# An eight-expert attention layer: opening reordered, a third values buffer, and row-maxima moves issued by ScalarE

### Which function is being tuned?

```
h = relu(layernorm(x @ rW1.T + rb1) * ln_g + ln_b)
probs = softmax(h @ rW2.T + rb2)            # 8 experts, top 2 kept and renormalised
for each expert:                            # qW, kW, vW, oW of 256 x 256, 16 heads of 16
    q, k, v = x @ qw.T + qb, x @ kw.T + kb, x @ vw.T + vb
    p = softmax(q k^T * scale)              # over all 512 tokens of the sequence
    out += ((p v) @ ow.T + ob) * gate       # gate is 0 where the expert wasn't picked
```

### What does the change do?

The opening list is put in another order. The values of tile n+2 instead of n+1 are projected in round n; the values of the first eight tiles go round three buffers instead of two, and the third lies in the room of a weight (`k1`) of the last layer, whose load is put off until that buffer is free. The moves of the row maxima are issued by ScalarE behind its copy instead of by SyncE. The low half of an expert's weights (GpSimd) gets a step of its own, `split_low`. Three key splits of the opening are on VectorE instead of one, and GpSimd's splits of tile 2 wait for the split maxima of tile 0. Gates, bias, the gather and query projection of tile 2, and a load of weights have other places.

```diff
@@ round_plan
-             4: [("max_split", n + 1, 0), ("project_v", n + 1, 0), ("project_v", n + 1, 1), ("values_taken", n + 1),
+             4: [("max_split", n + 1, 0), ("project_v", n + 2, 0), ("project_v", n + 2, 1), ("values_taken", n + 2),
                  ("save_y", n - 2), ("load_q", n + 4)],
-             5: [("select", n + 3), ("gather_k", n + 3, 0), ("split_w", n + 3), ("save_v", n + 1), ("load_kv", n + 5)],
+             5: [("select", n + 3), ("gather_k", n + 3, 0), ("split_w", n + 3), ("split_low", n + 3), ("save_v", n + 2), ("load_kv", n + 5)],
@@ START, behind the routing steps
-START += [("split_k", 0, 1), ("move_k_low", 0), ("ranks", 0), ("project_v", 1, 0), ("select", 0), ("gather", 0), ("gathered", 0),
-          ("select", 1), ("project_v", 1, 1), ("project_q", 0), ("q_taken", 0), ("move_q_high", 0), ("values_taken", 1), ("split_q", 0), ("split_w", 2),
-          ("move_q_low", 0), ("move_k_high", 1), ("save_k", 0), ("split_k", 1, 0), ("split_k", 1, 1),
-          ("gates_made", 0), ("gather", 1), ("gathered", 1), ("project_q", 1),
-          ("q_taken", 1), ("split_q", 1), ("move_q_high", 1), ("move_k_low", 1), ("move_q_low", 1), ("load_q", 2),
-          ("select", 2)]
-ON_VECTOR = [(1, 0)]
+START += [("split_w", 2), ("ranks", 0), ("project_v", 1, 0), ("select", 0), ("split_k", 0, 1), ("move_k_low", 0), ("move_k_high", 1),
+          ("gather", 0), ("gathered", 0), ("select", 1), ("project_q", 0), ("load_q", 2), ("q_taken", 0), ("move_q_high", 0),
+          ("project_v", 1, 1), ("gather", 1), ("gathered", 1), ("project_q", 1), ("values_taken", 1),
+          ("split_k", 1, 0), ("split_k", 1, 1), ("split_q", 0), ("split_low", 2), ("move_q_low", 0), ("save_k", 0), ("move_k_low", 1),
+          ("gates_made", 0), ("q_taken", 1), ("move_q_high", 1), ("split_q", 1), ("move_q_low", 1), ("select", 2)]
+ON_VECTOR = [(0, 1), (1, 0), (1, 1)]
 BEHIND = {
-    ("move_max", 0, 0): [("move_k_high", 2), ("save_v", 0), ("save_k", 1)],
+    ("move_max", 0, 0): [("move_k_high", 2), ("load_kv", 4), ("save_v", 0), ("save_k", 1)],
...
-    ("maxima", 0, 5): [("gates", 0), ("gates_kept", 0)],
-    ("maxima", 0, 7): [("bias", 0), ("bias_added", 0)],
+    ("maxima", 0, 4): [("project_v", 2, 0)],
+    ("maxima", 0, 5): [("project_v", 2, 1), ("values_taken", 2)],
+    ("maxima", 0, 7): [("gates", 0), ("gates_kept", 0)],
+    ("maxima", 1, 0): [("gather", 2), ("gathered", 2)],
+    ("maxima", 1, 2): [("project_q", 2), ("q_taken", 2), ("move_q_high", 2), ("split_q", 2)],
+    ("maxima", 1, 4): [("bias", 0), ("bias_added", 0)],
+    ("maxima", E - 1, 4): [("load_signs", 0)],
...
-QK_DEEP, V_DEEP = 3, 2
+QK_DEEP = 3
+V_BUFFER = [m % 3 for m in range(E)] + [m % 2 for m in range(E, M)]
+V_BEFORE = [max((k for k in range(m) if V_BUFFER[k] == V_BUFFER[m]), default=None) for m in range(M)]
...
-        values = [sc.sb(f"values{i}", [P, V_WIDTH]) for i in range(V_DEEP)]
+        values = [sc.sb(f"values{i}", [P, V_WIDTH]) for i in range(2)]
+        values.append(signs.words[1][:].rearrange("p k n -> p (k n)").bitcast(F32))
@@ SyncE
-            def move_max(r, m, c):
-                r.wait(max_taken, two_count(m, c))
-                sp.dma_start(qs[m % QK_DEEP][SPLIT_ROWS:MAX_ROWS, c * HC:(c + 1) * HC, :], nm[c][:]).then_inc(max_moved[c], 16)
...
+            def load_signs(r, _):
+                last = max(m for m in range(E) if V_BUFFER[m] == 2)
+                r.wait(summed, step_count(last, STEPS - 1))
+                r.wait(v_saved, v_saved_count(last))
+                signs.load_second(sp)
@@ ScalarE
+            def move_max(r, m, c):
+                if m >= QK_DEEP:
+                    r.wait(scores, step_count(m - QK_DEEP, STEPS - 1))
+                r.wait(max_taken, two_count(m, c))
+                act.dma_start(qs[m % QK_DEEP][SPLIT_ROWS:MAX_ROWS, c * HC:(c + 1) * HC, :], nm[c][:]).then_inc(max_moved[c], 16)
@@ GpSimd
             def split_k(r, m, c):
                 if (m, c) not in ON_VECTOR:
-                    if (m, c) == (0, 1):
-                        pool.wait_ge(masked, 1)
                     if (m, c) == (2, 0):
                         r.wait(k_low, two_count(1, 1))
+                    if m == 2:
+                        r.wait(max_split, two_count(0, c))
```

More of the change, by code:

```diff
@@ L812, in round_plan @@
     return plan
-STATIC = ("project", "project_taken", "split_k", "move_k_high", "move_k_low", "save_k", "project_v", "values_taken", "save_v", "save_y", "split_w", "load_kv")
+STATIC = ("project", "project_taken", "split_k", "move_k_high", "move_k_low", "save_k", "project_v", "values_taken", "save_v", "save_y", "split_w", "split_low", "load_kv")
 LATE = ("gather_k", "gather_v", "scatter", "added_up", "slots")
@@ L1075, in value_columns @@
             start = 2 * (k * D + h * DH)
-            return values[m % V_DEEP][:, start:start + 2 * DH]
+            return values[V_BUFFER[m]][:, start:start + 2 * DH]
         def split_parts(r, does, steps, raw, parts, low_sem):
@@ L1127, in save_v @@
                 r.wait(v_saved, v_saved_count(m - 1))
-                if m < V_DEEP:
+                if V_BEFORE[m] is None:
                     r.wait(v_ones, m + 1)
-                sp.dma_start(v_kept[m * P:(m + 1) * P, :], values[m % V_DEEP][:]).then_inc(v_saved, 16)
+                sp.dma_start(v_kept[m * P:(m + 1) * P, :], values[V_BUFFER[m]][:]).then_inc(v_saved, 16)
             def save_y(r, m):
@@ L1173, in _ @@
             Rounds(sp, {"move_k_high": move_k_high, "move_k_low": move_k_low,
-                        "move_q_low": move_q_low, "move_max": move_max, "save_k": save_k, "save_v": save_v, "save_y": save_y,
-                        "move_out": move_out, "load_kv": load_kv, "load_q": load_q, "load_o": load_o, "load_w1": load_w1})
+                        "move_q_low": move_q_low, "save_k": save_k, "save_v": save_v, "save_y": save_y,
+                        "move_out": move_out, "load_kv": load_kv, "load_q": load_q, "load_o": load_o, "load_w1": load_w1, "load_signs": load_signs})
         @block.tensor
@@ L1472, in values_taken @@
                 r.wait(v_made, 2 * (m + 1))
[L1473 to L1477, removed]
+                if V_BEFORE[m] is not None:
+                    r.wait(summed, step_count(V_BEFORE[m], STEPS - 1))
+                    r.wait(v_saved, v_saved_count(V_BEFORE[m]))
+                nc.scalar.copy(values[V_BUFFER[m]][:].rearrange("p (c n a) -> p c n a", c=2, a=2)[:, :, :, 0],
                                pair_of("project_v", m, 0)).then_inc(v_taken, 1)
@@ L1509, in _ @@
             Rounds(act, {"attend": attend, "project_taken": project_taken, "values_taken": values_taken,
-                         "max_taken": max_copied, "evacuate": evacuate, "split_w": split_w, "q_taken": q_taken, "move_q_high": move_q_high, "gathered": gathered,
+                         "max_taken": max_copied, "move_max": move_max, "evacuate": evacuate, "split_w": split_w, "q_taken": q_taken, "move_q_high": move_q_high, "gathered": gathered,
                          "output_taken": output_taken, "route_norm": route_norm, "route_turn": route_turn,
@@ L1762, in _, with split_low @@
         def _(pool):
-            def split_w(r, m):
+            def split_low(r, m):
                 if m >= 2:
@@ L1811, in gather_v @@
                 r.wait(v_fetched, fetched_count(m - 1))
-                r.wait(summed, step_count(m - V_DEEP, STEPS - 1))
-                fetch(values[m % V_DEEP][:], v_kept, w_row[:, m - E:m - E + 1], v_fetched)
+                r.wait(summed, step_count(V_BEFORE[m], STEPS - 1))
+                fetch(values[V_BUFFER[m]][:], v_kept, w_row[:, m - E:m - E + 1], v_fetched)
             def load_q(r, m):
@@ L1831, in _ @@
             pool_steps = Steps(pool, pool_own)
-            Rounds(pool, {"split_w": split_w, "split_k": split_k, "split_q": split_q, "norm": norm,
+            Rounds(pool, {"split_low": split_low, "split_k": split_k, "split_q": split_q, "norm": norm,
                           "gather_k": gather_k, "gather_v": gather_v, "load_q": load_q, "load_o": load_o, "fetch_y": fetch_y})
@@ L1844, in __init__ @@
         self.signs_in = sc.sem("signs_in")
-        self.loads = [(out, io[n], self.signs_in) for out, n in zip(self.words + [self.sv], ("k0", "k1", "k2", "sv"))]
+        self.loads = [(out, io[n], self.signs_in) for out, n in ((self.words[0], "k0"), (self.words[2], "k2"), (self.sv, "sv"))]
+        self.second_words = io["k1"]
     def place(self, weights):
@@ L1854, in place_rest, with load_second @@
         self.w2 = sc.sb("w2", [P, OC, D], F32R)
+    def load_second(self, sp):
+        sp.dma_start(self.words[1][:], self.second_words).then_inc(self.signs_in, 16)
     def loaded(self, dve):
-        dve.wait_ge(self.signs_in, 16 * len(self.loads))
+        dve.wait_ge(self.signs_in, 16 * (len(self.loads) + 1))
     def make_first(self, nc):
```

### What did one profiled run look like?

How to read it: one execution, slowest core, us unless ns; L and a number is a source line. 1 busy time by engine, 2 the same in 40 slices (tenths; PEclk the granted TensorE clock), 3 DMA queues, 4 the chain that set the end, 5 groups by cost and what they waited for, 6 DMA issues and landing times. The chain is left out here.

```text
span 390.2 us, 9000 instructions; the slowest of 8 cores (375.3 to 390.2 us)
## 1 busy us (share of the span) xinstructions
PE 342.1 (88%) x3603; PEld 255.1 (65%) x3603; DVE 245.0 (63%) x457; ACT 199.3 (51%) x336; POOL 163.1 (42%) x180
## 2 busy tenths in 40 slices
PE   3979799767788899999999999995799899999996
PEld 2727588645545666766677757654465567898896
DVE  4379874627696875656666675772389845565324
ACT  2324646333166377676758574762366673545331
POOL 0048604577124629374775906250341731020335
PEclk9999999969699899999999999996699999999999
DMA  6873003777885765979478696999191611000000
GB/s 145 227 240 88 0 2 89 204 221 203 271 245 164 198 209 162 299 218 271 179 195 294 163 318 154 274 235 282 42 253 65 200 57 29 3 0 2 3 0 29
DMA packets 39045, 60.76 MB, mean 156 GB/s; under 512 B 5955, under 2 KB 23195, under 8 KB 36891
## 3 DMA queue, kind: packets, MB, share of 16 engines
q1 hardware_dynamic: 32475, 48.05, 42.9%
q0 software_dynamic: 1776, 9.96, 8.7%
q10 hardware_dynamic: 4752, 2.16, 2.3%
HBM read 24.10 MB, written 15.99 MB: 103 GB/s over the span
## 5 line engine op out<-in xcount | busy, mean ns | idle before, releaser
L1518 DVE TENSOR_REDUCE experts_nmx<-ps 128x2 f32<-128x1024 f32 x88 | 107.0, 1221 | 71.7 <-PE ps L1312 71.5
L1424 ACT ACTIVATE experts_prob<-ps 128x1024 f32<-128x1024 f32 x88 | 90.1, 1025 | 65.4 <-PE ps L1326 61.1
L1326 PE MATMUL ps<-experts_qs,experts_ks 99*128 99x128 bf16 x704 | 56.1, 224 | 6.9 <-DVE experts_nmx L1518 3.8
L1312 PE MATMUL ps<-experts_ks,experts_qs 96*128 96x512 bf16 x176 | 55.3, 398 | 7.3 <-DMA experts_qs<-experts_parts_q 4.4
L1344 PE MATMUL ps<-experts_prob,experts_values 128*32 128x128 f32 x1408 | 57.7, 282 | 0.9 <-ACT experts_prob L1424 0.5
L1326 PEld LDWEIGHTS ps<-experts_qs,experts_ks 99*128 99x128 bf16 x704 | 40.9, 99 | 25.5 <-issue 17.3
L1344 PEld LDWEIGHTS ps<-experts_prob,experts_values 128*32 128x32 f32 x1408 | 33.7, 110 | 27.5 <-issue 20.5
L126 PE MATMUL ps<-main_const 128*128 128x128 f32 x298 | 40.5, 284 | 1.2 <-PEq L975 0.6
L126 PEld LDWEIGHTS ps<-main_const 128*128 128x128 f32 x298 | 37.9, 198 | 3.5 <-issue 2.3
L1789 POOL TENSOR_TENSOR experts_nd<-experts_nd 128x128 f32<-128x128 f32 x21 | 9.6, 457 | 64.9 <-DVE experts_nd L1550 64.9
L970 POOL TENSOR_TENSOR expert_weights_w_low<-expert_weights_w_raw,expert_weights_w_high 128x1024 fp32r<-128x1024 f32 x8 | 19.8, 2476 | 31.9 <-ACT expert_weights_w_high L964 31.9
(11 more groups left out here) (298 smaller groups left out, 606.5 us busy)
## 6 DMA issues: line engine op xcount, KB each, us to landing
experts_ks<-experts_parts_k SPq DMA_DIRECT2D x48, 256.0 KB, 3.9
v_kept<-experts_values SPq DMA_DIRECT2D x8, 1024.0 KB, 7.1
k_kept<-experts_parts_k SPq DMA_DIRECT2D x8, 768.0 KB, 5.8
expert_weights_w_raw<-in_e_kv SPq DMA_DIRECT2D x8, 512.0 KB, 5.4
experts_nd<-experts_out_sb SPq DMA_DIRECT2D x44, 64.0 KB, 3.9
experts_qs<-experts_parts_q ACTq DMA_DIRECT2D x33, 64.0 KB
experts_qs<-experts_parts_q SPq DMA_DIRECT2D x33, 64.0 KB
expert_weights_wq<-in_e_q SPq DMA_DIRECT2D x8, 256.0 KB, 4.7
```

Of the source, the lines that this page charges most:

```text
L1312: last = nc.tensor.matmul(pair_of("maxima", m, a)[:, j, :], qs[m % QK_DEEP][0:SPLIT_ROWS, 2 * a + j, :], ks[m % QK_DEEP][0:SPLIT_ROWS, 2 * ...
L1326: last = nc.tensor.matmul(pair_of("attend", m, a)[:, j, p * T:(p + 1) * T], ks[m % QK_DEEP][:, HC * c + h, k * P:(k + 1) * P], qs[m % QK_D ...
L1424: nc.scalar.activation(prob[:, k, :, :].rearrange("p (j h) n -> p j (h n)", j=2), pair_of("attend", m, a), ACT.Exp, scale=DH ** -0.5).then ...
L1518: nc.vector.tensor_reduce(nmx[:, 2 * a:2 * a + 2], pair_of("maxima", m, a), AX.X, ALU.max, negate=True)\
```

### How fast was the old version?

| | before |
|---|---|
| median of 3 runs (lowest to highest) | 394.34 us (394.26 to 400.03) |
| profiled execution: its time; span of its slowest core | 392.0 us; 390.2 us |
| spans of the eight cores | 375.3 to 390.2 us |
| TensorE busy | 342.1 us (88%) |
| VectorE, ScalarE, GpSimd busy | 245.0, 199.3, 163.1 us |
| mean granted TensorE clock, by core | 0.952 to 0.986 |
| moved by transfers | 60.76 MB, mean 156 GB/s |

### Faster or slower?

The edit cost 1.4% of the run time.

The changed kernel took 398.84 us (median of 20 runs, 395.64 to 410.52), the kernel before 394.30 us (20 runs, 389.15 to 411.42). The ratio is 1.0135, 95% interval 1.0100 to 1.0171: slower by about 5.3 us, where 10 us less were forecast. In some executions of either kernel the cores of one die run at a lower granted clock and the time is longer, and the ratio leaves those out.

What follows compares the result with a forecast made beforehand. The prediction took TensorE as the limit in steady rounds, with gains only where it waits and then runs at a lower clock: 2 + 2 + 1.5 + 3 + 3 - 1.5 = 10 us, so 384 us, range 375 to 392.

Steps and rivals of the forecast that it cites:

- The query path 2 us shorter: Opening: projecting queries ahead of the values' second half and freeing GpSimd for the query split was to gain 2 us.
- 2 us for the split maxima and 1.5 us for the bias: Opening: holding tile 2's key split until the maxima are split gains 2 us; bias behind first attention steps, 1.5 us.
- 3 us back from the clock: Opening and second stretch: with TensorE's waits gone, 3 us lost to the lower granted clock was to come back.
- The values paid back later: Opening: tile 2's values, projected earlier, were to be paid back later; no term in the sum.
- 3 us late from ScalarE's own queue: Late: row-maxima moves in ScalarE's queue were to escape the wait behind large loads, worth 3 us with the clock.
- 1.5 us for 22 issues on ScalarE: Cost of 22 issues at about 0.79 us, some 17 us in all; most were to fit, so 1.5 us charged.
- The forecast's strongest way to the other side: Issues between ScalarE's exponentials delay each round by 1.6 us, over 11 rounds, giving 401 us; chance of slower 0.06.

### Why was the prediction wrong?

The main cause of the 1.35% is the order of transfers: the change puts issues and large transfers ahead of the small things that TensorE waits for next, in three places. Each alone put back took the kernel, changed otherwise, from 1.0135 of the time before to about 1.00. Putting two transfers of the opening (1 MB) behind three small query moves gave 0.9988 (0.9914 to 1.0061), putting the first two exponentials ahead of ScalarE's issue of tile 2's query moves 0.9984 (0.9934 to 1.0034), and giving the row-maxima moves back to SyncE 1.0027 (0.9987 to 1.0068). The intervals do not rank them, and they do not add: the first and the third together gave 0.9976 (0.9926 to 1.0026).

By the end of the steady rounds the cores had lost some 6 us in the mean. The order of transfers and issues makes the 1.6 us up to the first row maximum and the 2.5 us of the steady rounds: each went when its own cause was put back. The 2.0 us between, from the first row maximum to the first exponential of tile 1, answer to two edits, and the runs do not tell how much belongs to which: this stretch became 2.7 us shorter with the exponentials first, and 2.9 us shorter with the values projected as late as before, which alone brought the whole to 1.0037 (0.9983 to 1.0092) as well.

Point by point, in means of the eight cores where no core is named:

- *The query path 2 us shorter.* This step failed first. GpSimd's query split did begin 1.5 us sooner, but beside VectorE's three key splits it took 3.3 us instead of 2.0 us, and ended only 0.2 us sooner. Then its moves stood in SyncE's queue behind tile 1's high key parts (768 KB) and tile 2's query weights (256 KB), which nothing needed for another 20 us: the first scores began 3.5 us behind the last issue instead of 2.0 us. The first row maximum came 1.6 us later, not 2 us sooner. With those two transfers behind the query moves it came 2.4 us sooner than in the change, with the split as slow as before; with the weights alone behind, 0.6 us. The Trainium skill, page "DMA: Bandwidth & Descriptors", section "Two DMAs through the same engine are not ordered", says that descriptors of one queue of one transfer engine start in order; the trace agrees, with these 1.5 us. On the split, the page "SBUF — State Buffer" of the Trainium skill, section "Who interferes with whom", says that a VectorE instruction with two SBUF inputs contends with a GpSimd instruction that reads SBUF; the trace agrees, 3.3 against 2.0 us.
- *2 us for the split maxima and 1.5 us for the bias.* Both waits went, 2.20 and 1.52 us on the slowest core, and from the first row maximum to the first attention scores the cores took 20.5 us instead of 23.2 us. But from there to the first exponential of tile 1 they took 26.1 us instead of 21.3 us. The overlap with ScalarE's issues was left out: in both kernels the moves of tile 2's queries stand ahead of the first exponentials in ScalarE's order, and the change projects those queries right ahead of the first attention step: on the slowest cores the three issues, 1.91 us together, began 1.0 us behind the first attention scores instead of 0.3 us ahead of them, and TensorE waited 2.1 to 2.5 us for an exponential on every core (0.1 to 1.7 us before).
- *3 us back from the clock.* From the first row maximum to the first exponential of tile 1 the time at the lower level rose from 12.5 to 15.5 us. The forecast took the idle stretches away and did not ask where new ones arise. With the exponentials first, the wait was 0.2 to 0.4 us, this time 8.8 us, and the stretch 2.7 us shorter. That stretch also holds the values of tile 2; with the values put back alone, the time at the lower level was 11.8 us.
- *The values paid back later.* They were not. The forecast put the earlier projection at nothing in its sum. With the values put back the opening was 3.1 us shorter, and the last rounds took only 0.5 us longer for it. The round that lost its projection waits 1.4 to 3.0 us for tile 8's gathered keys instead, which no core does with the values put back: the projection had covered that wait.
- *3 us late from ScalarE's own queue.* This step failed too: the queue did not spare the move its wait. The 2.92 us that it counts, for the move of tile 7's second row maxima, stood on one core of eight, the slowest; there the move landed 12.0 us after its issue, on the others after 4.5 to 8.5 us. No core waits for it in the changed kernel, but the move lands no sooner: 5.4 us after its issue (median of the cores), 5.2 us before. With the moves issued by SyncE again it was 5.5 us, and no core waited either. So the lost wait is luck: it was that of one core in one execution, whose round took 26.4 us, where five of the other seven cores took 16.4 to 17.5 us.
- *1.5 us for 22 issues on ScalarE.* The term was too small: 2.5 us in the four steady rounds, 0.4 to 0.8 us a round, gone with the moves on SyncE again (84.9 against 87.3 us). ScalarE's 14.24 of 20 us busy said that there was room; the order said that there was none just there, since a row-maxima issue of 0.75 us, an exponential, query issues of 2.08 us and the next exponential follow each other without a gap. The forecast's strongest way to the other side named this, at 1.6 us a round; it is less than half of that.

What stays open: why the gains do not add. With the row-maxima moves on SyncE again, alone or with the small query moves first, the three issues of tile 2's query moves took 2.2 to 3.6 us instead of 1.9 us, and the wait for the first exponentials was 2.4 to 3.8 us; that this is the whole reason is not shown. The three put back together, and the exponentials first with the values as before, were not tried.

### What carries over to other kernels?

Read a reordered list as one list for each queue: for every small transfer that an engine waits for, add up the bytes that are issued ahead of it, in its own queue and in the others, and for every issue on a computing engine look at what comes next in that engine's order, not at its busy share. Before work is moved out of a round, ask what wait it had covered there. And read a wait on all cores before it is counted: the worst stall of the slowest core was its own here.

### What did the runs show of the hardware?

- A small move waited for the large ones issued ahead of it, whichever engine issued it. SyncE issues 3 MB in the opening within 4 us (key moves of 768 KB, a load of 512 KB, saves of 1,024 and 768 KB). With the row-maxima moves on SyncE, the 6 KB move right behind these landed 8.1 us after its issue (median of the cores). In the changed kernel a move of the same size, issued by ScalarE 2.6 us behind them, landed 5.3 us after its issue, 7.9 us behind the last of them; in the kernel before, where it stands ahead of them, it took 2.0 us. The Trainium skill, page "DMA: Bandwidth & Descriptors", section "Issuing engines are not separate DMA queues", says that issuing from several engines only saves the time of the issue; the trace agrees, with these 7.9 and 8.1 us.
- An issue on ScalarE took 0.75 us in steady rounds, but 1.30 us at 100.89 us on core 4 of the changed kernel, where the transfer engines' share was 0.99.
- In round 0 of the changed kernel (from tile 0's first exponential to tile 1's) every core, after its wait of 2.1 to 2.5 us, had 3.4 to 10.2 us at the lower clock level; before, six cores with waits of 0.6 to 1.2 us stayed at the upper level, and the cores with 0.1 and 1.7 us had 4.4 and 3.4 us at the lower. An eight-matmul attention group took 0.62 us at the upper level and 1.03 us at the lower.
- A VectorE operation on 128x16 values took 2.28 us at 79.25 us, beside GpSimd's split of weights, and 0.17 us in the kernel before.
